# Plain fp32 products and an earlier first column and row of L in a graph-network integration kernel

### What is the reference?

```python
h0 = relu(layernorm(x))                          # x: (16, 512, 128)
h = einsum('bnd,ed->bne', h0, fc_in_w) + fc_in_b
alph = sigmoid(alpha_train)[:, None]
w_eff = w * clip(d, 0, 1) @ w.T
dt = 1 / 8
for _ in range(8):
    ax = einsum('nm,bmd->bnd', adj, h)           # adj: (512, 512)
    f = alph * 0.5 * (ax - h) + h @ w_eff - h + h0
    h = h + dt * f
out = x + h
```

### Which lines change?

All products with R are single plain fp32 matmuls in place of three fp32r ones: R's powers 5 to 8, F times the powers 1 to 8, and the two bias products. The splits of R, of the input matrix F and of the bias square are gone. The transposes of L's first block column stand on TensorE ahead of the powers 5 to 8, and the first row of L is made by VectorE instead of ScalarE; on VectorE the first column and row of L come before the first sums for C. Seven terms of the C sums move to earlier places among L's work, before the layer norm. Z for graph 0 and the second bias product use other PSUM banks, so that Z for graph 0 waits for x0 transposed instead of for a low part of L squared. The gate takes one operation fewer. There are 25 fillers at the start instead of 20, and 5, 5 and 8 between the powers instead of 4, 4 and 8. The declarations of semaphores are left out below.

```diff
@@ -37,8 +37,8 @@
 EPS = 1e-5
 GIANT = STEPS // 2
 
-WARM_UP = 20
-FILL_R = (4, 4, 8)
+WARM_UP = 25
+FILL_R = (5, 5, 8)
 
 
 def shell_blocks(t_count):
@@ -94,13 +94,10 @@
 
         d_clip, wTd = sb("d_clip", [P, 1]), sb("wTd", [P, P])
         R = sb("R", [P, STEPS + 1, P])
-        R_hi, R_lo = pair("R", [P, STEPS + 1, P])
-        F_hi, F_lo = pair("F", [P, P])
 
         C = sb("C", [P, 2, GIANT, P])
         C_hi, C_lo = pair("C", [P, 2, GIANT, P])
-        ones_square = sb("ones_square", [P, P])
-        b_square_hi, b_square_lo = pair("b_square", [P, P])
+        ones_square, b_square = sb("ones_square", [P, P]), sb("b_square", [P, P])
         G = sb("G", [P, 2, GIANT, P])
         B = sb("B", [P, T, GIANT * P])
 
@@ -129,7 +126,8 @@
         ps_fr = [ps_tp[0], ps_tp[1]]
         ps_x0T = [ps_st[0], ps_st[1]]
         ps_q = ps_step[1]
-        ps_g = [ps_tp[0], ps_st[1]]
+        ps_g = [ps_tp[0], ps_acc[1]]
+        ps_z = [ps_st[0], ps_acc[0]]
 
 
         cols_in, mats_in, b_in, row_in = sem("cols_in"), sem("mats_in"), sem("b_in"), sem("row_in")
@@ -198,9 +195,6 @@
                 pool.wait_ge(L_hi_set, k + 1)
                 nc.gpsimd.tensor_tensor(L_lo[:, k], L[:, k], L_hi[:, k].bitcast(F32), ALU.subtract).then_inc(L_lo_set, 1)
 
-            pool.wait_ge(F_hi_set, 1)
-            nc.gpsimd.tensor_tensor(F_lo[:], fc_sb, F_hi[:].bitcast(F32), ALU.subtract).then_inc(F_lo_set, 1)
-
             pool.wait_ge(C_hi_set, 1)
             nc.gpsimd.tensor_tensor(C_lo[:, 0], C[:, 0], C_hi[:, 0].bitcast(F32), ALU.subtract).then_inc(C_even_lo_set, 1)
 
@@ -217,11 +211,6 @@
             nc.scalar.activation(exp_alpha[:], alpha_sb, ACT.Exp, scale=-1.0).then_inc(exp_set, 1)
             nc.scalar.activation(unused[:, 1:2], ones[:], ACT.Sqrt)
 
-            def r_high(n):
-                act.wait_ge(R_set, 3 + n)
-                four = slice(1 + 4 * n, 5 + 4 * n)
-                nc.scalar.activation(R_hi[:, four, :], R[:, four, :], ACT.Copy).then_inc(R_hi_set, 1)
-
             def l_column(s):
 
                 if s == 0:
@@ -233,17 +222,17 @@
             def l_row(s):
 
                 at = shell_start[s] + T - s
-                if s == 0:
-                    act.wait_ge(row_in, 16)
                 nc.scalar.activation(L[:, s, s + 1:T, :], adj_sb[:, at:at + T - 1 - s, :], ACT.Copy,
                                      scale=gate[:, s:s + 1]).then_inc(L_row_set, 1)
 
             def l_high(k):
                 act.wait_ge(L_dve_set, k + 1)
-                if k < T - 1:
-                    act.wait_ge(L_row_set, k + 1)
-                elif k:
-                    act.wait_ge(L_col_set, k)
+                if k == 0:
+                    act.wait_ge(L_row0_set, 1)
+                if k == T - 1:
+                    act.wait_ge(L_col_set, T - 1)
+                if 0 < k < T - 1:
+                    act.wait_ge(L_row_set, k)
                 nc.scalar.activation(L_hi[:, k], L[:, k], ACT.Copy, accum_out=u_col[:, k:k + 1]).then_inc(L_hi_set, 1)
 
             def lt_high(k):
@@ -264,7 +253,7 @@
 
             def z_high(b):
                 act.wait_ge(Z_done, b + 1)
-                nc.scalar.activation(ZT_hi[:, b], ps_acc[b][:], ACT.Copy).then_inc(Z_hi_set, 1)
+                nc.scalar.activation(ZT_hi[:, b], ps_z[b][:], ACT.Copy).then_inc(Z_hi_set, 1)
 
             def x0T_whole(b):
                 act.wait_ge(x0T_lo_set, b + 1)
@@ -287,11 +276,9 @@
                                                ACT.Copy, scale=float(comb(STEPS, j)))
                 ins.then_inc(G_set, 1)
 
-            r_high(0)
             l_column(0)
-            l_row(0)
+            lt_high(0)
             l_high(0)
-            lt_high(0)
             l_column(1)
             l_row(1)
             l_high(1)
@@ -301,12 +288,9 @@
             l_column(2)
             l_row(2)
             l_high(2)
-            r_high(1)
             lt_high(2)
             l_high(3)
             g_whole(0)
-            act.wait_ge(mats_in, 16)
-            nc.scalar.activation(F_hi[:], fc_sb, ACT.Copy).then_inc(F_hi_set, 1)
             act.wait_ge(ln_chain, 5)
             nc.scalar.activation(std[:], var_eps[:], ACT.Sqrt).then_inc(std_set, 1)
             lt_high(3)
@@ -350,22 +334,14 @@
                 nc.tensor.matmul(ps_tp[1][:, 0:(hi + 1 - lo) * P], R[:, by, :], R[:, lo:hi + 1, :],
                                  start=True, stop=True).then_inc(R_done, 1)
 
-            def high_powers_of_r():
-
-                pe.wait_ge(R_lo_set, 1)
-                product(ps_tp[1][:], (R_hi[:, 4, :], R_lo[:, 4, :]), (R_hi[:, 1:5, :], R_lo[:, 1:5, :]), True,
-                        True).then_inc(R_done, 1)
-
             def fr(n):
 
                 if n:
                     pe.wait_ge(R_set, 4)
                 else:
+                    pe.wait_ge(mats_in, 16)
                     pe.wait_ge(G_set, 1)
-                pe.wait_ge(F_lo_set, 1)
-                pe.wait_ge(R_lo_set, n + 1)
-                four = slice(1 + 4 * n, 5 + 4 * n)
-                product(ps_fr[n][:], (F_hi[:], F_lo[:]), (R_hi[:, four, :], R_lo[:, four, :]), True, True).then_inc(FR_done, 1)
+                nc.tensor.matmul(ps_fr[n][:], fc_sb, R[:, 1 + 4 * n:5 + 4 * n, :], start=True, stop=True).then_inc(FR_done, 1)
 
             def transpose_l(k):
 
@@ -373,7 +349,9 @@
                 if k < T - 1:
                     pe.wait_ge(L_col_set, k + 1)
                 if k:
-                    pe.wait_ge(L_row_set, k)
+                    pe.wait_ge(L_row0_set, 1)
+                if k > 1:
+                    pe.wait_ge(L_row_set, k - 1)
                 if k >= 2:
                     pe.wait_ge(LT_lo_set, k - 1)
                 for r in range(T):
@@ -411,9 +389,12 @@
 
             def make_z(b):
                 pe.wait_ge(x0_lo_set, b + 1)
-                pe.wait_ge(L2T_lo_set, b + 1)
+                if b:
+                    pe.wait_ge(L2T_lo_set, 1)
+                else:
+                    pe.wait_ge(x0T_set, 1)
                 for m in range(T):
-                    ins = product(ps_acc[b][:], (x0_hi[:, b, m, :], x0_lo[:, b, m, :]), (LT_hi[:, m, :], LT_lo[:, m, :]),
+                    ins = product(ps_z[b][:], (x0_hi[:, b, m, :], x0_lo[:, b, m, :]), (LT_hi[:, m, :], LT_lo[:, m, :]),
                                   m == 0, m == T - 1)
                 ins.then_inc(Z_done, 1)
 
@@ -429,18 +410,18 @@
             def make_g(n):
 
                 if n:
-                    pe.wait_ge(x0T_set, NB)
-                pe.wait_ge(b_lo_set, 1)
-                pe.wait_ge(R_lo_set, n + 1)
-                four = slice(1 + 4 * n, 5 + 4 * n)
-                product(ps_g[n][:], (b_square_hi[:], b_square_lo[:]), (R_hi[:, four, :], R_lo[:, four, :]), True,
-                        True).then_inc(G_done, 1)
+                    pe.wait_ge(R_set, 4)
+                    pe.wait_ge(L2T_lo_set, 2)
+                pe.wait_ge(b_square_set, 1)
+                nc.tensor.matmul(ps_g[n][:], b_square[:], R[:, 1 + 4 * n:5 + 4 * n, :], start=True, stop=True).then_inc(G_done, 1)
 
             def make_q(t, b):
 
                 n = NB * t + b
                 if n >= len(ps_q):
                     pe.wait_ge(q_set, n + 1 - len(ps_q))
+                elif n == 3:
+                    pe.wait_ge(G_set, 2)
                 nodes = slice(t * P, (t + 1) * P)
                 product(ps_q[n % 4][:], (x0T_hi[:, b, nodes], x0T_lo[:, b, nodes]), (C_hi[:, 0], C_lo[:, 0]), True, False)
                 product(ps_q[n % 4][:], (ZT_hi[:, b, nodes], ZT_lo[:, b, nodes]), (C_hi[:, 1], C_lo[:, 1]), False,
@@ -463,8 +444,10 @@
                 for m in range(T // 2):
                     split(m)
                     for n in range(T):
-                        if m == 0 and s == 0 and n == 3:
-                            pe.wait_ge(G_set, 2)
+                        if m == 0 and s == 0 and n == 2:
+                            pe.wait_ge(Z_lo_set, 1)
+                        elif m == 0 and s == 0 and n == 3:
+                            pe.wait_ge(x0T_set, NB)
                         elif m == 0 and s == 1:
                             pe.wait_ge(q_set, T + n + 1)
                         elif m == 0 and s >= 2:
@@ -487,11 +470,11 @@
             powers_of_r(2, 2, 1, 2)
             warm_up(FILL_R[2])
             pe.wait_ge(ident_set, 1)
-            high_powers_of_r()
             transpose_l(0)
+            powers_of_r(3, 4, 1, 4)
             make_g(0)
+            l2_high_part(0)
             transpose_l(1)
-            l2_high_part(0)
             l2_low_parts(0)
             transpose_l(2)
             l2_high_part(1)
@@ -535,11 +518,6 @@
                 nc.vector.tensor_scalar(R[:, lo:hi + 1, :], ps_tp[1][:, 0:(hi + 1 - lo) * P], 1.0, None,
                                         ALU.mult).then_inc(R_set, 1)
 
-            def r_low(n):
-                dve.wait_ge(R_hi_set, n + 1)
-                four = slice(1 + 4 * n, 5 + 4 * n)
```

(60 more changed lines are left out.)

### What did one profiled run look like?

The page is one execution under the profiler, slowest core; times in us unless marked ns, Lnnn a source line. Parts: engine busy times, 40 slices in busy tenths (PEclk is TensorE's granted clock), DMA queues, the critical chain, the costliest instruction groups (busy, mean ns, idle before and its releaser), DMA issues.

```text
span 74.1 us, 1143 instructions; the slowest of 8 cores (71.4 to 74.1 us)
## 1 busy us (share of the span) xinstructions
PE 67.2 (91%) x409; PEld 58.6 (79%) x409; DVE 52.7 (71%) x148; ACT 27.4 (37%) x64; POOL 12.8 (17%) x21
## 2 busy tenths in 40 slices
PE   4779679999999996699999999999999999999950
PEld 4657458778888875588889998888899999999940
DVE  1087480699979997999999999858976492492350
ACT  6190563999330548474660300202202260260000
POOL 5134006157900000000033000403412000000000
PEclk9999999999999999999999999999999999999999
DMA  0969930000000000000000000000000000000043
GB/s 7 132 191 262 302 99 0 0 0 9 0 0 4 0 0 4 0 0 0 0 0 0 9 0 0 0 0 0 0 0 0 0 0 9 0 0 0 0 163 121
DMA packets 2021, 2.43 MB, mean 33 GB/s; under 512 B 224, under 2 KB 1504, under 8 KB 2016
## 3 DMA queue, kind: packets, MB, share of 16 engines
q1 hardware_dynamic: 2016, 2.36, 12.3%
HBM read 1.84 MB, written 0.52 MB: 32 GB/s over the span
## 4 chain that ended last, share of the span: by engine, by line
PE 62%; DVE 17%; ACT 11%; DMA 4%; issue 2%; ACTq 0%
PE ps_acc L339 10%; PE ps_acc L341 10%; PE ps_acc L340 10%; PE ps_tp L339 6%; PE ps_tp L341 6%; PE ps_tp L340 6%; DMA cols<-columns 4%; PE ps_st L341 3%; PE ps_st L339 3%; PE ps_st L340 3%; DVE R_lo L528 3%; DVE normed L567 3%; PE ps_tp L350 3%; DVE C L637 2%; ACT L_hi L247 2%; DVE x0T_lo L531 2%
## 5 line engine op out<-in xcount | busy, mean ns | idle before, releaser
L280 ACT ACTIVATE S_hi<-S 128x256 fp32r<-128x256 f32 x12 | 5.0, 418 | 19.5 <-DVE S L613 19.5
L341 PE MATMUL ps_acc<-S_hi,L2T_lo 128*128 128x256 f32 x32 | 9.0, 280 | 0.0
L339 PE MATMUL ps_acc<-S_hi,L2T_hi 128*128 128x256 f32 x32 | 8.9, 279 | 0.0
L340 PE MATMUL ps_acc<-S_lo,L2T_hi 128*128 128x256 f32 x32 | 8.9, 279 | 0.0
L528 DVE TENSOR_TENSOR S_lo<-S,S_hi 128x256 fp32r<-128x256 f32 (+1 forms) x14 | 7.0, 508 | 0.3
L637 DVE SCALAR_TENSOR_TENSOR C<-R,C 128x128 f32<-128x128 f32 x25 | 6.8, 328 | 0.1
L199 POOL TENSOR_TENSOR L_lo<-L,L_hi 128x512 fp32r<-128x512 f32 x4 | 5.3, 1313 | 8.2 <-ACT L_hi L247 8.2
L340 PEld LDWEIGHTS ps_acc<-S_lo,L2T_hi 128*128 128x128 f32 x32 | 6.0, 188 | 0.0
L339 PEld LDWEIGHTS ps_acc<-S_hi,L2T_hi 128*128 128x128 f32 x32 | 6.0, 187 | 0.0
L341 PEld LDWEIGHTS ps_acc<-S_hi,L2T_lo 128*128 128x128 f32 x32 | 6.0, 188 | 0.0
L345 PE MATMUL ps_acc<-warm 128*128 128x128 bf16 x36 | 4.6, 313 | 1.0 <-DVE warm L655 1.0
(11 more groups left out here) (160 smaller groups left out, 176.5 us busy)
## 6 DMA issues: line engine op xcount, KB each, us to landing
xs<-x_rows SPq DMA_DIRECT2D x2, 256.0 KB, 6.1
out<-y SPq DMA_DIRECT2D x4, 128.0 KB, 1.7
adj_sb<-adj_shell SPq DMA_DIRECT2D x1, 320.0 KB, 6.1
adj_sb<-adj_column SPq DMA_DIRECT2D x1, 256.0 KB, 4.1
adj_sb<-adj_row SPq DMA_DIRECT2D x1, 192.0 KB, 4.8
adj_sb<-adj_shell SPq DMA_DIRECT2D x1, 192.0 KB, 6.0
mats<-matrices SPq DMA_DIRECT2D x1, 128.0 KB, 6.0
cols<-columns SPq DMA_DIRECT2D x1, 67.0 KB, 2.9
```

Source lines behind the costliest of these rows:

```text
L280: nc.scalar.activation(S_hi[(s + 1) % 2][:, t], S[:, t], ACT.Copy).then_inc(S_hi_set, 1)
L339: nc.tensor.matmul(o, a[0], b[0], start=start, stop=False)
L340: nc.tensor.matmul(o, a[0], b[1], start=False, stop=False)
L341: return nc.tensor.matmul(o, a[1], b[0], start=False, stop=stop)
```

### How long did it take before?

| | before |
|---|---|
| device time, median of 3 runs | 75.5 us (75.25 to 75.6) |
| profiled execution, its own time | 75.87 us |
| span of its slowest core (core 7) | 74.1 us |
| span of the fastest core (core 2) | 71.4 us |
| PE busy | 67.2 us (91%) |
| DVE busy | 52.7 us (71%) |
| ACT busy | 27.4 us (37%) |
| POOL busy | 12.8 us (17%) |
| chain that ended last | PE 62%, DVE 17%, ACT 11%, DMA 4% |

### What was expected?

TensorE, working its list in order, was taken to set the end, slowest on the core whose clock rises late. About 0.3 us from the list plus 1.3 us from the clock gave 1.6 us gained: 73.9 us, range 72.7 to 75.3.

### Did it help?

Change in run time: -3.3%.

| | before | after |
|---|---|---|
| device time, median | 75.44 us (75.25 to 75.6, 4 runs) | 72.96 us (72.86 to 73.08, 4 runs) |
| ratio of after to before | | 0.9673 (95% interval 0.9644 to 0.9701) |
| profiled execution, its own time | 75.87 us | 72.93 us |
| slowest and fastest core, span | 74.1 and 71.4 us | 71.1 and 70.1 us |
| PE busy, slowest core | 67.2 us | 66.3 us |

The change gained 2.5 us. The spread between the cores fell from 2.7 to 1.0 us, and even the slowest core is now 0.3 us quicker than the fastest of before. From here on "quick" and "slow" are TensorE's two rates, 2.4 and 1.2 GHz.

A forecast was written before the change was run, and what follows sets the result against it.

The forecast's parts named there:

- the wait for R_lo: TensorE's stand before the high powers of R on the slowest core; its removal was entered as 1.14 us gained.
- The slowest core is the one whose clock rises late: First L-squared products with low parts: 14.70 us on the slowest core, 12.00 us on the fastest, whose TensorE was already quick.
- The rise near 10 us: TensorE, busy without a hole from 4 us, turns quick near 10 instead of 13 us, giving some 1.3 us.
- The price of the fillers: Two more fillers on TensorE were entered as 0.2 us added.
- What the list gives without the clock, 0.3 us: Without an earlier clock rise: 1.14 + 0.62 - 0.2 - 0.9 - 0.4 (slow rate), near 0.3 us gained.
- The plain fp32 products, 0.9 us for five: A 512-column plain product takes about 0.9 us against some 0.7 for three replaced; five add about 0.9 us, more when slow.
- Z without its wait, 0.62 us: TensorE's 0.62 us wait before Z goes, since graph 0 no longer waits for a low part of L squared.
- The C sums ahead of the layer norm: Way to a loss: seven sums, about 1.7 us of VectorE, delay x0 and the rise stays late on one core: 76.0 us.

### Why the prediction had the right direction and a gain that was too small

The forecast was 73.9 us, 1.6 us gained; 72.96 us was measured, 2.5 us gained.

**The main cause.** The gain has two parts. One is TensorE's clock on the slowest core: with nothing changed but products of zeros ahead of R's powers and in the wait for R_lo (the low part of R's powers 1 to 4; below, the old kernel with both fillings), the old kernel came to 74.19 us, a ratio to its own old runs of 0.9893 (0.9852 to 0.9934), so 0.5 to 1.1 us. The other is the rewritten list with fewer waits, and it is at least as large: between that kernel and the changed one, both with every core quick by about 7 us, lie 1.2 us of device time by the medians (74.19 and 72.96 us) and 1.0 us of span at like cores (72.1 and 71.1 us), and by the two ratios, 0.9893 and 0.9673, about 1.7 us. The forecast had it the other way round, 1.3 us from the clock and 0.3 us from the list. What each move in the list gives is read from the rows; only the C sums were run apart.

**The slowest core is the one whose clock rises late: right, and incomplete.** Before, the first L products with low parts began at 14.70 us on the slowest core and at 12.00 us on the fastest. About 1 us of that 2.7 us was no clock: the slowest core of the profile also got its first load late (first product with w at 4.22 us, at 3.1 to 3.2 us on the others). And the clock does not only rise late. With the new fillers alone in the old kernel three cores turned quick, stood still for 1.73 us, and ran at a granted clock of 0.50 behind it; that kernel took 74.86 us, and in each of its ten executions one to five cores fell back so. With ten more products of zeros in that wait instead, and no other change, the old kernel took 74.41 us, and in none of its four executions did a core fall back. Core 1 of the kernel before shows the same fall in its stretches (us, busy us by engine, PEclk, DMA share, GB/s):

```profile
6.00:8.00 2.00, 0.55 (x9) 0.38 (x7) 1.30 (x5) 1.21 (x3) 0.00 (x0) 1.00 1.00 279
8.00:10.00 2.00, 1.71 (x5) 1.35 (x6) 1.26 (x6) 0.95 (x3) 0.36 (x1) 0.55 0.87 232
```

TensorE was busy for 0.55 of 2 us, and then the granted clock was 0.55 on the mean. The Trainium skill says of this, in "TensorE: Matmul & The Clock Gate", Part 1, that "the default state is throttled, and activity releases the throttle"; these traces agree, at 0.50 and 1.00 of the full clock. What decides between two cores with the same wait is not shown: of the cores that waited 1.73 or 1.74 us some fell back and some did not.

**The rise near 10 us: too late, and priced too high.** The sum took the rise from 13 to 10 us, worth 1.3 us, as half of the 2.7 us between the cores. With both the fillers and the unbroken list every core was quick by about 7 us, and yet the clock gave 0.5 to 1.1 us: about 1 us of the 2.7 us was the late load. The changed kernel with the old fillers did have cores that stayed slow to 10 us, and took 74.29 us: the forecast of the clock described the reordered list without its fillers. The price of the fillers was put at 0.2 us, for the two between the powers; the five more ahead of the first product with w were left out, and they moved that product from 3.2 to 3.65 us on seven of the cores.

**What the list gives without the clock, 0.3 us: the step that was most in error.** It was 1.0 us of span and at least 1.2 us of device time. The wait for R_lo was entered with the slow core's 1.14 us, but a core that is quick ends its fillers sooner and waits longer for the same R_lo, 1.8 us on the fastest core of before, with 0.3 us more ahead of the next transposes. Once all cores are quick the removed waits are worth that. From the old kernel with both fillings to the changed one, the first L products with low parts moved from 12.71 to 10.90 us on cores that turned quick at about the same time, a lead of 1.81 us.

**The plain fp32 products, 0.9 us for five: right, as far as the traces show.** At the quick rate the high powers of R take 0.87 us from start to start (7.89 to 8.76 us) against 0.77 us for the three they replace on the fastest core of before (8.23 to 9.00 us), whose first one also carries a short hold behind the wait; three such products without a hold take 0.70 us (Z's, for instance), and five times 0.87 less 0.70 us is 0.85 us. "FP8 and Floating Point Precision" of the Trainium skill, TensorE Precision Notes, counts four passes for true fp32; 0.87 us is 3.8 times the 0.23 us of one fp32r product, which agrees. What the change from three products to one gives or costs by itself, with the list as it is, was not run.

**Z without its wait, 0.62 us: right.** The wait is absent after. Between the old kernel with both fillings and the changed one, the lead grew from 0.47 us at the product with x0 transposed to 1.24 us at Z, of which 0.15 us comes from elsewhere. No run changed Z's wait alone.

**The C sums ahead of the layer norm: named only as the way to a loss, and real.** With them put back behind the layer norm the changed kernel took 71.78 us instead of 72.96 us. Between the first low parts and the product with x0 transposed the lead fell from 1.8 to 0.5 us. With the sums put back that stretch took 13.7 us (10.38 to 24.07 us) instead of 14.6 us (10.90 to 25.49 us), against 13.25 us in the old kernel with both fillings: so 0.9 us of the lost 1.3 us is the sums, and 0.4 us remains, in which lie the plain products of F. The forecast should have had the 1.2 us in its sum. That the measured time still fell inside the stated range is in part luck, as the errors worked against each other: the removed waits were worth more than was put down, the clock was worth less, and the sums took part of it back.

### What carries over to other kernels?

The time of an eight-core kernel is that of its unluckiest core, so compare fast and slow cores of one profile before pricing a change: here they differed by 2.7 us, and no single core's rows gave the price. A wait of TensorE in the first 10 us cost its own length here and on some cores then the rate of what followed; products of zeros inside it cost nothing, and gave 1 us by themselves. When an engine's work is moved earlier, look for the next thing that engine owes on the chain: seven sums of 0.3 us ahead of the layer norm took back 1.2 us.

### What was not expected of the hardware?

The clock fell to a half after a wait of only 1.73 us (on one core eight quick fillers in 0.61 us, then the first 512-column product at 0.60 us and the next ones at 0.63 us), on three of eight cores of one run and not on the other five, which waited 1.55 to 1.94 us (on two of the three the first product behind the wait still took 0.47 us and the rate fell during the next two). Cores that run the same list to within 0.1 us turned quick at different times: in the kernel after core 7 by 4.1 us and core 2 near 7 us, and this nearly is the 1.0 us between their spans of 70.1 and 71.1 us: their first low parts begin at 9.95 and 10.90 us, and their waits are the same to 0.1 us.
